# Attention inside a hybrid network: the probabilities-values products of two steps issued together, four steps of probabilities kept, arenas of three slots

**Profiler page.** One profiled execution on the slowest core, in us unless ns is written; L12 is line 12 of the kernel. 1 busy time (PEld: TensorE's weight loads), 2 busy tenths in 40 slices (PEclk: granted clock), 3 DMA queues, 4 the chain that ended last, 5 costly groups with the idle time before them and its releaser, 6 DMA issues. The chain is left out here.

```text
span 2189.2 us, 31568 instructions
## 1 busy us (share of the span) xinstructions
PE 1881.5 (86%) x11664; PEld 1031.1 (47%) x11664; DVE 1467.1 (67%) x3002; ACT 1058.1 (48%) x1825; POOL 159.0 (7%) x137
## 2 busy tenths in 40 slices
PE   7677999789999897997776899978999988799777
PEld 5533437434444563436462343743444466343556
DVE  6768836478885457848766783547888545783876
ACT  5333563425666441565343256342566644256534
POOL 0310000000000000004131000000000000000413
PEclk9778999969999997998988799996999999699898
DMA  6037000331110116100013600043110012700001
GB/s 208 26 71 123 3 7 36 89 75 30 18 17 2 41 43 118 17 1 1 6 43 90 107 2 19 23 89 75 32 17 17 2 41 50 120 8 1 0 9 41
DMA packets 48994, 94.17 MB, mean 43 GB/s; under 512 B 9864, under 2 KB 42296, under 8 KB 43384
## 3 DMA queue, kind: packets, MB, share of 16 engines
q1 hardware_dynamic: 48832, 92.07, 19.5%
HBM read 67.70 MB, written 23.56 MB: 42 GB/s over the span
## 5 line engine op out<-in xcount | busy, mean ns | idle before, releaser
L1375 DVE TENSOR_REDUCE mx<-ps 128x1 f32<-128x512 f32 (+3 forms) x1216 | 749.8, 660 | 164.1 <-PE ps L1171 102.1
L1354 ACT ACTIVATE probs<-ps 128x1024 f32<-128x1024 f32 (+3 forms) x768 | 587.4, 810 | 348.6 <-PE ps L1190 247.4
L1167 PE MATMUL ps<-arena_k,arena_q 83*128 83x512 bf16 (+7 forms) x1536 | 477.0, 361 | 68.1 <-DMA arena_k<-parts_scratch 27.9
L1187 PE MATMUL ps<-arena_q,arena_k 99*128 99x512 bf16 (+7 forms) x1536 | 401.7, 331 | 14.9 <-ACT probs L1354 7.4
L1167 PEld LDWEIGHTS ps<-arena_k,arena_q 96*128 96x128 bf16 (+1 forms) x1536 | 140.9, 104 | 434.1 <-DVE mx L1375 312.7
L1206 PE MATMUL ps<-probs,v_aug 128*9 128x512 f32 (+7 forms) x3072 | 322.3, 492 | 0.0
L1187 PEld LDWEIGHTS ps<-arena_q,arena_k 99*128 99x128 bf16 (+1 forms) x1536 | 149.8, 99 | 143.4 <-ACT probs L1354 57.1
L1190 PE MATMUL ps<-masks,idb 128*128 128x128 bf16 x1024 | 202.8, 223 | 0.0
L1171 PE MATMUL ps<-masks,idb 128*128 128x128 bf16 (+2 forms) x704 | 190.4, 270 | 0.0
L672 ACT ACTIVATE sd<-var 128x1 f32<-128x1 f32 x144 | 29.2, 203 | 229.0 <-DVE var L625 229.0
L1405 DVE RECIPROCAL rec<-ps 128x16 f32<-128x16 f32 x64 | 16.1, 251 | 158.0 <-PE ps L1217 158.0
(11 more groups left out here) (179 smaller groups left out, 2933.8 us busy)
## 6 DMA issues: line engine op xcount, KB each, us to landing
parts_scratch<-attn_tok SPq DMA_DIRECT2D x36, 384.0 KB, 3.1
arena_q<-parts_scratch SPq DMA_DIRECT2D x96, 128.0 KB, 7.3
wL_lo<-wlo_scratch SPq DMA_DIRECT2D x4, 2144.0 KB, 7.8
arena_k<-parts_scratch SPq DMA_DIRECT2D x16, 384.0 KB, 6.8
arena_q<-parts_scratch SPq DMA_DIRECT2D x96, 64.0 KB
parts_scratch<-un SPq DMA_DIRECT2D x12, 384.0 KB, 3.0
arena_k<-parts_scratch SPq DMA_DIRECT2D x16, 256.0 KB, 8.6
arena_k<-parts_scratch SPq DMA_DIRECT2D x32, 128.0 KB, 9.7
```

Source lines behind the costliest of these rows:

```text
L1167: mm = pe.matmul(bank[:, h, :], aug_q[0:rows1, s, h0 + h, t * P:(t + 1) * P], aug_k[0:rows1, s, h0 + h, half * CHUNK:half * CHUNK + n], st ...
L1187: mm = pe.matmul(ps[:, bank, 0:N], aug_k[0:rows2, s, h, j * P:(j + 1) * P], aug_q[0:rows2, s, h, q0:q0 + N], start=True, stop=(j < 4 * c))
L1354: act.activation(probs[:, i % 4, :, 0:N], ps[:, b:b + 2, 0:N], ACT.Exp, scale=scale).then_inc(exp_done, 1)
L1375: dve.tensor_reduce(mx[:, g % 2, half, t, h0:h0 + per], ps[:, p1_bank(i), 0:per * n].rearrange("p (h n) -> p h n", h=per), AX, ALU.max).th ...
```

**Timings so far.**

| what | value |
|---|---|
| time, median of 3 runs | 2192.34 us (2191.07 to 2195.93) |
| profiled execution: its time, its span | 2190.88 us, 2189.2 us |
| PE busy in the span | 1881.5 us (86%) |
| DVE busy | 1467.1 us (67%) |
| ACT busy | 1058.1 us (48%) |
| granted PE clock, 500 to 700 us (inside the loop over groups) | 1.00 |
| PE, DVE, ACT busy from 507.5 to 538.5 us (31 us) | 30.55, 25.44, 19.10 us |
| starts of successive copies `arena_q<-mT`, one per group | 505.16, 537.14, 569.12, 601.10 us |

**Task.**

```python
scores = jnp.einsum('bhqd,bhkd->bhqk', Q, K) / jnp.sqrt(jnp.asarray(D_KV, x.dtype))
scores = jnp.where(causal, scores, jnp.asarray(-jnp.inf, scores.dtype))
attn = jax.nn.softmax(scores, axis=-1)
out = jnp.einsum('bhqk,bhkd->bhqd', attn, V)
```

**Modification.**

`values` is no longer called in every step but in the steps with even k, there twice in a row, for the two steps before. `probs` has room for four steps in place of two, and the exponentials wait for `values` of four steps back. The arenas have three slots in place of four, so group g + 3 is loaded once pass 2 of group g is done. After the last group two calls of `values` remain in place of one.

```diff
-SLOTS = 4
+SLOTS = 3
+RING_STEPS = 4
+RING = 2048 * SLOTS
-RING = 8192
@@
-            arena_q, arena_k, probs = psb_("arena_q", [P, 8192]), psb_("arena_k", [P, 8192]), psb_("probs", [P, 4, 2, CHUNK])
+            arena_q, arena_k, probs = psb_("arena_q", [P, RING]), psb_("arena_k", [P, RING]), psb_("probs", [P, 2 * RING_STEPS, 2, CHUNK])
@@ def values(g, k):
-                                       probs[:, 2 * (step % 2) + h // 2, h % 2, 0:N], start=(j == 0), stop=(j == 4 * c + 3))
+                                       probs[:, 2 * (step % RING_STEPS) + h // 2, h % 2, 0:N], start=(j == 0), stop=(j == 4 * c + 3))
@@ def pe(pe, skip):
-                            elif place == 2 and prev[0] >= 0:
+                            elif place == 2 and k % 2 == 0 and prev[0] >= 0:
+                                values(prev[0], prev[1] - 1)
                                 values(*prev)
@@
+                values(groups - 1, len(PASS2) - 2)
                 values(groups - 1, len(PASS2) - 1)
@@ def act(act, skip):
-                            if i >= 4 and pair == 0:
-                                act.wait_ge(pv_done, g * len(PASS2) + k - 1)
+                            step = g * len(PASS2) + k
+                            if step >= RING_STEPS and pair == 0:
+                                act.wait_ge(pv_done, step - RING_STEPS + 1)
                             b = 2 + 2 * (i % 2)
-                            act.activation(probs[:, i % 4, :, 0:N], ps[:, b:b + 2, 0:N], ACT.Exp, scale=scale).then_inc(exp_done, 1)
+                            act.activation(probs[:, 2 * (step % RING_STEPS) + pair, :, 0:N], ps[:, b:b + 2, 0:N], ACT.Exp, scale=scale).then_inc(exp_done, 1)
```

**Estimate beforehand.** TensorE, nearly gapless, and VectorE, close behind through two PSUM banks, bound the loop. About +1.0 us in each of 26 groups, less 1 us in each of six last groups, gave +20 us: 2212 us, between 2172 and 2236 eight times in ten.

**Effect.** The kernel now needs 3.0% more time.

| | before | after |
|---|---|---|
| time, median | 2194.14 us (4 runs, 2191.07 to 2196.57) | 2259.73 us (4 runs, 2254.56 to 2260.83) |
| ratio, 95% interval | 1 | 1.0295 (1.0277 to 1.0312) |
| span of the profiled execution | 2189.2 us | 2259.2 us |
| PE, DVE, ACT busy | 1881.5, 1467.1, 1058.1 us | 1894.7, 1461.5, 1061.4 us |
| one group in the loop (`turn_out` to `turn_out`) | 32.00 us (650.89 to 682.89) | 33.87 us (671.33 to 705.20) |

The change made the kernel 65.6 us slower; 2212 us was forecast. No engine has noticeably more work. From the first `turn_out` to the last, the six attentions take 31.4 us more per row of the batch, 62.8 of the 70.0 us between the two spans.

What follows compares the result with a forecast made beforehand.

Steps and rivals of the forecast that it cites:

- Both TensorE and VectorE bound the loop, with VectorE fed through two banks: Loop over groups: TensorE nearly gapless, VectorE close behind through two PSUM banks, seven maxima in a row at 0.64 us each.
- A joined pair saves 0.2 us of switches: Switches between bfloat16 score matmuls and float32 strips: 0.09 us ahead, about the same behind; at most 38 us in all.
- VectorE starves 1.0 to 1.4 us per wide block: Beside one wide joined block VectorE runs out of work for 1.0 to 1.4 us, against 0.74 us after one single block.
- Net loss of about 1.0 us per group in 26 groups: Groups with a following group's pass 1 dealt in: about +1.0 us each, in 26 groups.
- the three widest pairs: Steps without values there: TensorE runs into full banks, costing 0.3 to 0.4 us per pair after their savings.
- The narrow pairs keep their 0.2 us: Narrow joined pairs of a group: the 0.2 us of saved switches per pair remains.
- The wait ahead of the turn of the maxima is a cost, partly the same time: At the turn, TensorE would wait some 0.8 us once the single block ahead moves away, partly overlapping the other waits.
- The last groups gain 1 us each: Six last groups, without a following group's pass 1: 1 us less in each, 6 us taken off the sum.
- The third slot costs nothing: Arenas with three slots: no cost, since a load has most of a 32 us group to land.

**Why the prediction was right on the side and wrong on the size.**

The main cause: joining makes one float32 block of 1.84 us, longer than the work that lies in the two banks of the maxima; VectorE idles 1.60 us beside it, can't catch up, and TensorE then waits for those banks. A group in the loop grew from 32.00 to 33.87 us: the joining saves 1.3 us of TensorE's time, but the gaps between matmuls grew from 1.12 to 4.33 us. With each maximum over half of its columns the joining cost only 0.5 us per group (31.35 against 30.84), and over an eighth it gained 0.4 us (30.47 against the same 30.84, a group that had no gap left). The second cause is the same thing at ScalarE: in the six last groups, which have no pass 1 to carry, ScalarE idles 1.3 us in each joined block, against 0.4 us before. With only those groups put back to single blocks the kernel took 2242.07 us, 17.7 less than with all joined; the loops over groups were 14.6 us shorter, 1.6 of it through the clock, so joining costs 2.2 us in each of these groups, 13 us in all.

Point by point:

- *Both TensorE and VectorE bound the loop, with VectorE fed through two banks.* Right: with the maxima halved and every matmul kept a group fell from 32.00 to 30.84 us, and its gaps from 1.12 us to none. The kernel fell further, from 2195.18 to 2099.24 us, mostly outside these loops.
- *A joined pair saves 0.2 us of switches.* Right: 0.12 us behind the block (1.84 us against 2 x 0.98) and 0.09 ahead of it. The Trainium skill, "TensorEngine Tiling (Array Packing)", section "Key Properties", says that a change of tiling mode drains TensorE; the trace agrees that such a change takes time: the entry into the column strips costs 0.09 us and the way out 0.12 us, while `turn_out`, float32 over the full array, has no such lead-in.
- *VectorE starves 1.0 to 1.4 us per wide block.* Right, if a little low: 1.60, 1.20, 1.39 and 1.28 us at the four joined blocks of a group that are 1.6 us and longer.
- *Net loss of about 1.0 us per group in 26 groups.* This step failed in its size. The loss was 1.87 us from group to group where a full pass 1 is carried (20 intervals, 37 us), and 7 us over the six intervals in which pass 1 runs out. The mis-sized term is what TensorE waits: with the 1.2 us of switches that six pairs were to save, the net 1.0 us means about 2.2 us of new gaps per group. The starts of the matmuls show 3.2 us: twelve gaps of 4.33 us in all, against four of 1.12 us before. The forecast counted gaps at the three widest pairs and the turn; they also stand in the steps of the narrow pairs, one of them (0.27 us) behind the exponentials and not the maxima.
- *The narrow pairs keep their 0.2 us.* Wrong: with only the narrow pairs joined the time was 2196.48 us against 2193.23, a group 32.07 us. The steps that lose their `values` get gaps of 0.3 us there too, behind VectorE or behind the exponentials.
- *The wait ahead of the turn of the maxima is a cost, partly the same time.* The same time altogether: with the turn issued two places later a group stayed at 33.90 us, and the wait stood at the next pass 1 block, which needed a bank (1.55 us by the starts, where ahead of the turn and behind it there had been 1.49).
- *The last groups gain 1 us each.* The step that failed outright, in its sign: they were counted as if TensorE alone set their pace, since no maxima stand beside them. ScalarE was nearly gapless there (gaps of 0.4 us), so what a block outlasts the work in its two pairs of banks by goes straight to the end: -6 us was forecast, and with these groups alone put back to single blocks +13 us showed.
- *The third slot costs nothing.* Right: with both rings as in the change and single blocks the kernel took 2192.85 us against 2193.23.

Sum: from the first `turn_out` to the last the six loops grew by 62.8 us, 37 in the full groups, 19 in the last ones and 7 in between (of which about 3 from the clock, below). Some 6 of the 19 are no loss: joining moves one `values` call of 0.98 us behind the mark at which the last interval starts. That leaves 57 us; the other 9 of the 65.6 lie ahead of the first `turn_out` and outside the loops, and no run takes them apart. The forecast had 26 - 6 = 20.

**What to carry to other kernels.**

Before joining blocks of one engine to save switches, compare the length of the joined block with the work that the *other* engines hold in their buffers: two banks of 0.64 us can't bridge 1.84 us, and what they lose isn't caught up if they are nearly as busy. Ask this of every stage by itself, also of the tail in which another engine sets the pace. A wait ahead of one instruction isn't its price: move the instruction and see whether the wait stays. And before comparing two intervals, see whether the edit has moved work across one of their marks.

**What the runs showed of the hardware that was not expected.**

With single blocks, halving the columns of the maxima brought 96 us in medians and 86.6 us between the two profiled spans, though TensorE was shown busy 30.55 of 31 us in the loop. Only 28 us of that came off the six loops; 59 us lie outside them, for instance between the last `turn_out` of the first attention and the first one of the second, a stretch with the first group's pass 1: 159.1 us (309.32 to 468.46), before 170.6 (320.39 to 490.97). What in these stretches got shorter was not taken apart.

A gap can cost a second time through the clock. Ahead of the last group of both 32-head attentions the turn of its maxima waited 1.5 us, and the clock granted afterwards fell to half, which is 1.2 GHz, for about three microseconds. The turn and the block behind it, then the same block at the full clock in an attention with 16 heads, then the windows of the first (PEclk is the column behind POOL):

```profile
719.27 0.26 PE L1228 MATMUL ps<-idb,mparts 128*96 128x128 bf16 x1 [1.53 <-DVE mparts L1393]
...
720.14 3.17 PE L1207 MATMUL ps<-probs,v_aug 128*9 128x512 f32 x16
```

```profile
299.86 1.70 PE L1207 MATMUL ps<-probs,v_aug 128*17 128x512 f32 x16
```

```profile
719.00:720.00 1.00, 0.73 (x9) 0.66 (x9) 0.41 (x2) 0.09 (x1) 0.00 (x0) 1.00 0.00 0
720.00:723.00 3.00, 3.00 (x19) 0.44 (x16) 0.00 (x0) 0.99 (x2) 0.00 (x0) 0.52 0.06 14
723.00:724.00 1.00, 0.99 (x12) 0.57 (x8) 0.00 (x0) 0.21 (x1) 0.00 (x0) 0.74 0.00 0
724.00:726.00 2.00, 1.68 (x20) 0.88 (x24) 0.00 (x0) 1.38 (x4) 0.00 (x0) 1.00 0.00 0
```

The block of 512 and 384 queries there took 3.11 us (720.14 to 723.25), in the 16-head attentions, behind the same wait, 1.63 us (299.86 to 301.49) at the full clock: 1.5 us lost each time. With only the last groups single the clock fell so in one of the two 32-head attentions (that stretch took 30.79 us, the other 29.18), and with the turn two places later in neither. Why it falls in one case and not in the other is open.

The Trainium skill, "TensorE: Matmul & The Clock Gate", section "A second HAM failure mode: psum-queue depth-cycling", tells of a kernel in which small idle times of TensorE between groups of matmuls, from cycling through PSUM banks, made the clock swing. In the steady loop here it did not: with twelve gaps per group the granted clock stayed at 1.00 from 520 to 640 us.
